# One whole add per step, in place of two interleaved halves, in the attention layers of a graph kernel

## The chip, the core and the metric

The program runs on one core of one Trainium2 chip. Its five engines work from instruction streams of their own: TensorE (PE, matrix products and transposes), VectorE (DVE, elementwise work and scans), ScalarE (ACT, activations and copies), GpSimd (POOL, which here issues the indirect DMAs that gather table rows) and SyncE (SP, which issues plain DMAs). They are held in step by semaphores. The metric is the device time of the whole program in microseconds (us), lower is better, given as the median of three runs.

## What is computed

Four graph layers are applied one after the other to 6250 nodes with 256 features and 100,000 edges, which are sorted by destination:

```python
edge_index = jnp.stack([src, dst])
h = jnp.maximum(_layernorm(x, axis=-1), 0.0)
x = x + _L0_gnn_ref(h, ..., src, dst, edge_weight)            # weighted sum over edges
h = jnp.maximum(_layernorm(x, axis=-1), 0.0)
x = x + _L1_gnn_ref(h, ..., src, dst, edge_type_16)           # 16 relations, gated
h = jnp.maximum(_layernorm(x, axis=-1), 0.0)
x = x + _L2_gnn_ref(h, ..., edge_index)                       # attention, softmax over all edges
h = jnp.maximum(_layernorm(x, axis=-1), 0.0)
x = x + _L3_gnn_ref(h, ..., edge_index)                       # attention, softmax per destination
```

The change touches the last two. Their core, in layer 3, is

```python
e = jax.nn.leaky_relu(a_src[src] + a_dst[dst], NEG_SLOPE)
e_max = jax.ops.segment_max(e, dst, num_segments=N)
e_exp = jnp.exp(e - e_max[dst])
denom = jax.ops.segment_sum(e_exp, dst, num_segments=N)
alpha = e_exp / (denom[dst] + 1e-16)
out = jax.ops.segment_sum(h[src] * alpha[:, :, None], dst, num_segments=N)
```

with 8 heads of 32 features. Layer 2 runs through the same function of the kernel with other scores, and keeps for each node eight more columns, from which the softmax over all edges is made afterwards.

## The kernel before

**Tiles.** Nodes lie in 49 tiles of 128. `agg` holds one row of `W` = 272 columns for each node in SBUF: 256 feature sums, 8 weight sums, and in layer 2 eight more columns. Edges come in steps of 128, one tile of nodes per step; `G` = 8 steps are a batch, and each attention layer has 104 batches. The loop body holds `U` = 4 batches: a pass. The first four and the last four batches are written out ahead of and behind the loop, so that the loop runs 24 passes.

**The way of a batch b**, in `attention_edges(layer)`:

- VectorE copies the source numbers into `index` (`look_up`, L1059): in layer 3 at the end of the batch's part b-3, in layer 2 in the middle of part b-5.
- GpSimd issues eight gathers of 128 table rows each into `rows` (L963), each with a register operation and semaphore increment ahead of it. A gather waits until the step's sum of four batches earlier is done.
- ScalarE waits until all eight have landed and packs the scores (`take_in`, L983, the first instruction behind that wait). Then it makes the one-hot matrices `S` (L991, L997) and in layer 3 `ST` (L995, L1001) in the same part.
- TensorE transposes the packed scores (L1240). VectorE runs running-maximum scans over them (L1067, L1074, then L1082, L1084, L1096, L1102 a part later), and forms the differences `z` (L1117 to L1121 in layer 2, L1129 to L1142 in layer 3).
- ScalarE takes the exponentials (L1022, L1023), VectorE multiplies the gathered rows by them (`weigh`, L1155 and L1157).
- TensorE multiplies each step's rows by its one-hot matrix into one of four PSUM banks (`sums`, L1280). VectorE adds the bank to the step's tile of `agg` (`add`, L1178), after having scaled the first step's tile by the growth of the maximum (L1169, L1171).

**Order.** Each engine's order is as the code has it; nothing reorders it. VectorE's part b is: `weigh` of batch b+1; `join_steps` of b+2 (L1082, L1084); adds of steps 0 and 1; `take_carried`; add 2; L1096; add 3; L1102; add 4; in layer 2 L1059; add 5; in layer 3 `take_scores` (L1149); adds 6 and 7; `differences` of b+2 with the first scans of b+3. ScalarE's part b is: exponentials of b+1 (L1022, L1023), L1017, L1008 to L1010, `take_in` of b+3 (L976, L979, then the wait for the gathers, L983), then the one-hots of b+3. TensorE's part b is: sums 0 to 3, the small transposes of b+2 (L1264), in layer 3 the score products of b+2 (L1249), sums 4 to 7, the transpose of the maxima (L1271), and L1240 of b+3.

**The add.** A step's add is two instructions, `halves`: columns 0 to 127, and 128 to the end `WL` (272 in layer 2, so 144 columns; 264 in layer 3, so 136). The semaphore `added` counts both. Each half waits for the same half of the step before, since the two steps may fall on the same tile; behind step 0's scaling the first half waits only for the first of three scaling instructions, the second for all. TensorE waits for both halves of step g-4 before it fills that bank again (L1279).

Of the kernel before, what the change touches and what calls it, by code (L numbers as in the profile page):

```python
# [15 lines left out]
ALU = mybir.AluOpType  # L16
# [5 lines left out]
N, E, F, R = 6250, 100000, 256, 16  # L22
# [7 lines left out]
G = 8  # L30
# [37 lines left out]
def freed(eng, sem, value):  # L68

    if not isinstance(value, int) or value > 0:  # L70
        eng.wait_ge(sem, value)
# [800 lines left out]
def attention_edges(nc, t, ins, layer):  # L872
# [14 lines left out]
    with ctx:  # L887
        def sb(n, shape, dt=F32):
            return ctx.enter_context(nc.sbuf_tensor(name + n, shape, dt))

        def bank(n):
            return ctx.enter_context(nc.psum_tensor(name + n, [P, 512], F32))
# [5 lines left out]
        HJ = H * J  # L898
        V = slice(F, F + H)
        WL = F + H if leaky else W  # L900
        halves = slice(0, F // 2), slice(F // 2, WL)
        stage = sb("stage", [P, U, G, FIELDS])
        S, ST = sb("S", [P, U, G, P]), sb("ST", [P, G * P], BF16)
        index = sb("index", [P, U, G], I32)
# [20 lines left out]
        p_sum = [bank(f"psum{i}") for i in range(4)]  # L925
# [5 lines left out]
        s = {n: sem(n) for n in names}  # L931
# [7 lines left out]
        with nc.Block() as block:  # L939
# [108 lines left out]
            def _(dve):  # L1048
# [110 lines left out]
                def add(it, u, tile, some):  # L1159

                    b = it * U + u
                    for g in some:
                        here = t["agg"][:, bass.ds(tile[g], 1), :].rearrange("p a f -> p (a f)")
                        if g == 0:
                            dve.wait_ge(s["scale_in"], b + 1)
                            freed(dve, s["added"], b * G * 2)
                            old = here[:, 0:F].rearrange("p (h c) -> p h c", h=H)
                            for heads in (slice(0, H // 2), slice(H // 2, H)):
                                nc.vector.tensor_tensor(old[:, heads], old[:, heads], scale[:, heads].unsqueeze(2).to_broadcast([P, H // 2, C]),  # L1169
                                                        ALU.mult).then_inc(s["old_scaled"], 1)  # L1170
                            nc.vector.tensor_tensor(here[:, V], here[:, V], scale[:, :], ALU.mult).then_inc(s["old_scaled"], 1)  # L1171
                        dve.wait_ge(s["sum_done"], b * G + (g + 1))
                        for k, cols in enumerate(halves):
                            if g == 0:
                                dve.wait_ge(s["old_scaled"], b * 3 + (1, 3)[k])

                            freed(dve, s["added"], (b * G + g) * 2 + (k - 1))
                            nc.vector.tensor_tensor(here[:, cols], here[:, cols], p_sum[g % 4][:, cols], ALU.add).then_inc(s["added"], 1)  # L1178

                def batch(it, u):  # L1180
                    b = it * U + u
# [53 lines left out]
            def _(pe):  # L1235
# [37 lines left out]
                def sums(it, u, some):  # L1273
                    b = it * U + u
                    if some[0] == 0:
                        pe.wait_ge(s["made"], b + 1)
                        pe.wait_ge(s["weighed"], b + 1)
                    for g in some:
                        freed(pe, s["added"], (b * G + (g - 3)) * 2)  # L1279
                        nc.tensor.matmul(p_sum[g % 4][:, 0:WL], S[:, u, g, :], rows[:, u, g, 0:WL], start=True, stop=True).then_inc(s["sum_done"], 1)  # L1280
                        if g != G // 2 - 1:
                            continue
                        if leaky and exists(b + 1):
                            pe.wait_ge(s["a_in"], b + 2)
                        nc.tensor.matmul(p_scale, S[0:1, u, 0, :], growth[:, u % 2, :], start=True, stop=True).then_inc(s["scale_done"], 1)
# [212 lines left out]
```

## Time and profile before

| | us |
|---|---|
| median of 3 runs | 6661.27 |
| lowest and highest run | 6660.91, 6666.33 |
| span of the profiled execution | 6663.7 |
| layer 2's edges, in the profiled execution, about | 3950 to 5120 |
| layer 3's edges, about | 5430 to 6600 |

The profiled execution is 2.4 us above the median. Busy shares over its whole span are PE 64%, PE weight loads 41%, DVE 59%, ACT 30% and POOL 61%, but they mix nine stages with different limits. For this change only the two attention stages count: from 3950 to 5120 us and from 5430 to 6600 us, together 2340 of 6664 us. In them a loop with a steady period runs, so that the question is what sets the period of one batch: one reads one batch instruction by instruction, with the idle time ahead of each instruction and what ended it, and then counts how regular the pattern is over the stage.

### The profile page before, as it was taken

How to read it: one execution, taken by the hardware profiler on the slowest of the kernel's cores; microseconds unless marked ns; L12 is line 12 of the kernel's file. 1: busy time of each engine (PE TensorE's matmuls, PEld its weight loads, DVE VectorE, ACT ScalarE, POOL GpSimd, SP SyncE). 2: the span in 40 equal slices, each digit the busy share in tenths (PEclk: the TensorE clock that was granted, in tenths of full speed). 3: DMA queues.
4: the chain of work that ended last, by engine and by line, in shares of the span. 5: the costliest groups of instructions: out<-in, count | busy, mean ns of one | idle time of the engine just before them, and what ended most of it. 6: DMA issues, size and time to landing. Idle time of an engine off the chain costs nothing. (4 is left out here: it accounts for less than half of the span.)

```text
span 6663.7 us, 87213 instructions
## 1 busy us (share of the span) xinstructions
PE 4289.9 (64%) x13609; PEld 2721.7 (41%) x13610; DVE 3955.7 (59%) x13629; ACT 1970.9 (30%) x5679; POOL 4069.8 (61%) x3386
## 2 busy tenths in 40 slices
PE   1655554545359998898989646666666246677664
PEld 1544444444224443333333324444444135555553
DVE  2444444444352223666666767777777868888888
ACT  0322222222112221000000134444443245666663
POOL 2588888888600001777777247777776047777773
PEclk9877777777679998555555677777777677777776
DMA  6677777777754443333333223333333134555553
GB/s 196 152 104 104 104 104 104 104 105 104 128 187 149 141 151 125 101 101 100 101 101 101 61 72 96 96 96 96 96 97 79 62 103 145 144 145 147 146 146 110
DMA packets 492510, 766.84 MB, mean 115 GB/s; under 512 B 69206, under 2 KB 383980, under 8 KB 492262
## 3 DMA queue, kind: packets, MB, share of 16 engines
q0 software_dynamic: 240736, 445.53, 32.0%
q1 hardware_dynamic: 251606, 319.83, 15.1%
q14 instruction: 155, 1.27, 0.1%
q8 instruction: 13, 0.21, 0.0%
HBM read 505.58 MB, written 265.39 MB: 116 GB/s over the span
## 5 line engine op out<-in xcount | busy, mean ns | idle before, releaser
L963 POOL DMA_INDIRECT a_rows<-head_table,a_index x1664 | 1889.6, 1136 | 539.9 <-issue 366.8
L732 POOL DMA_INDIRECT sums<-e_sums,e_index x832 | 1310.6, 1575 | 421.1 <-DMA sums<-e_sums,e_index 169.9
L801 POOL DMA_INDIRECT e_rows<-msg_table,e_index x832 | 831.7, 1000 | 1103.1 <-DVE e_index L814 851.2
L1280 PE MATMUL a_psum<-a_rows,a_S 128*128 128x272 f32 (+1 forms) x3328 | 1293.5, 553 | 75.7 <-DVE agg L1178 65.8
L865 PE MATMUL e_psum<-e_rows,e_S 128*128 128x256 f32 x1664 | 964.8, 691 | 149.3 <-DMA e_rows<-msg_table,e_index 112.8
L1280 PEld LDWEIGHTS a_psum<-a_rows,a_S 128*128 128x128 f32 x3328 | 870.2, 277 | 313.5 <-DVE agg L1178 107.4
L1178 DVE TENSOR_TENSOR agg<-agg,a_psum 128x128 f32 (+2 forms) x3328 | 804.6, 285 | 127.7 <-PE a_psum L1280 98.6
L694 PE MATMUL e_psm<-e_M,e_S 128*128 128x128 f32 x1664 | 383.6, 423 | 764.0 <-DVE e_unused L671 764.0
L865 PEld LDWEIGHTS e_psum<-e_rows,e_S 128*128 128x128 f32 x1664 | 408.1, 303 | 706.0 <-DMA e_rows<-msg_table,e_index 349.8
L608 PE MATMUL n_pm<-agg,n_hT 128*128 128x512 f32 x1568 | 687.8, 597 | 0.0
L694 PEld LDWEIGHTS e_psm<-e_M,e_S 128*128 128x128 f32 x1664 | 356.4, 325 | 804.9 <-issue 778.5
L845 DVE TENSOR_TENSOR agg<-agg,e_psum 128x128 f32 x1664 | 382.4, 284 | 297.7 <-PE e_psum L865 293.3
L681 DVE TENSOR_TENSOR e_index<-e_off,e_stage 128x8 int32<-128x8 f32 x104 | 18.0, 173 | 836.3 <-DMA sums<-e_sums,e_index 836.2
L991 ACT ACTIVATE a_S<-col_no,a_stage 128x128 f32<-128x128 f32 x1664 | 507.9, 388 | 0.0
L1157 DVE TENSOR_TENSOR a_rows<-a_rows 128x2048 f32<-128x2048 f32 x208 | 472.6, 2272 | 0.0
L1264 PE MATMUL a_bank_join<-ident,a_join_up 1*72 1x1 f32 x208 | 36.2, 174 | 656.4 <-DVE a_join_down L1084 656.4
L608 PEld LDWEIGHTS n_pm<-agg,n_hT 128*128 128x128 f32 x1568 | 295.3, 191 | 353.3 <-issue 353.3
L547 DVE TENSOR_TENSOR n_msg<-n_pm,n_gate 128x512 f32<-128x512 f32 x196 | 135.6, 692 | 493.4 <-PE n_pm L608 493.4
L700 PE MATMUL e_psum<-agg,e_SM 128*128 x1664 | 425.9, 414 | 0.1
L466 ACT ACT_TABLE_LOAD x3 | 3.8, 1283 | 1387.4 <-DVE n_var L525 1387.4
L983 ACT COPY a_turned<-a_rows 128x64 f32<-128x64 f32 x208 | 62.0, 298 | 1127.5 <-DMA a_rows<-head_table,a_index 1127.5
L713 ACT COPY e_SM<-e_psm 128x512 f32<-128x512 f32 x208 | 121.7, 585 | 923.7 <-PE e_psm L694 923.7
(207 smaller groups left out, 5741.0 us busy)
## 6 DMA issues: line engine op xcount, KB each, us to landing
msg_table<-n_msg SPq DMA_DIRECT2D x49, 2048.0 KB, 7.5
e_srow<-src_step SPq DMA_DIRECT2D x104, 512.0 KB
a_loc_row<-loc_step SPq DMA_DIRECT2D x104, 512.0 KB
a_rows<-head_table,a_index POOLq DMA_INDIRECT x1664
sums<-n_zero SPq DMA_DIRECT2D x4, 6400.0 KB, 41.1
f_part<-sums SPq DMA_DIRECT2D x28, 896.0 KB
sums<-e_sums,e_index POOLq DMA_INDIRECT x832
e_rows<-msg_table,e_index POOLq DMA_INDIRECT x832, 2.8
```

The costliest lines, as they stand in the source:

```text
L608: last = nc.tensor.matmul(pm[slot][:, :], hT[:, par, c, :], w[:, c, p * 2 * F:(p + 1) * 2 * F], start=c == 0, stop=c == 1)
L694: last = nc.tensor.matmul(p_sm[half][:, g % 4, :], S[:, u, g, :], M[:, u, g, :], start=True, stop=True)
L700: last = nc.tensor.matmul(p_sum[pair][:, g % 2, :], SM[:, u, g, :], t["agg"][:, bass.ds(tile[g], 1), 0:F].rearrange("p a f -> p (a f)"), s ...
L732: nc.gpsimd.indirect_dma_start(t["sums"][k][:, :], bass.IndirectOffsetOnAxis(ap=index[:, u, g:g + 1], axis=0), sums[:, u, g, :], None, com ...
L801: nc.gpsimd.indirect_dma_start(rows[:, u, g, :], None, t["msg_table"][:, :], bass.IndirectOffsetOnAxis(ap=index[:, u, g:g + 1], axis=0)).t ...
L845: nc.vector.tensor_tensor(row[:, cols], row[:, cols], p_sum[g // 2][:, g % 2, cols], ALU.add).then_inc(added, 1)
L865: last = nc.tensor.matmul(p_sum[g // 2][:, g % 2, :], S[:, u % 2, g, :], rows[:, u, g, :], start=True, stop=True)
L963: nc.gpsimd.indirect_dma_start(rows[:, u, g, 0:F + H], None, t["head_table"][:, :], bass.IndirectOffsetOnAxis(ap=index[:, u, g:g + 1], axi ...
L991: last = nc.scalar.activation(S[:, u, g, :], t["col_no"][:, :], ACT.Abs, bias=stage[:, u, g, LOC:LOC + 1], scale=-1.0)
L1157: nc.vector.tensor_tensor(feats, feats, rows[:, u, :, V].unsqueeze(3).to_broadcast([P, G, H, C]), ALU.mult).then_inc(s["weighed"], 1)
L1178: nc.vector.tensor_tensor(here[:, cols], here[:, cols], p_sum[g % 4][:, cols], ALU.add).then_inc(s["added"], 1)
L1280: nc.tensor.matmul(p_sum[g % 4][:, 0:WL], S[:, u, g, :], rows[:, u, g, 0:WL], start=True, stop=True).then_inc(s["sum_done"], 1)
```

## The change

In `add` the two halves become one instruction over all `WL` columns. It waits for the step's sum, for the whole of the preceding step's add, and for step 0 also for all three scaling instructions. `added` rises by one a step in place of two, and the three waits on it are rescaled. Nothing is moved, and no other engine's work is changed.

```diff
@@ attention_edges
-        halves = slice(0, F // 2), slice(F // 2, WL)
@@ add
                         if g == 0:
                             dve.wait_ge(s["scale_in"], b + 1)
-                            freed(dve, s["added"], b * G * 2)
+                            freed(dve, s["added"], b * G)
                             old = here[:, 0:F].rearrange("p (h c) -> p h c", h=H)
...
                         dve.wait_ge(s["sum_done"], b * G + (g + 1))
-                        for k, cols in enumerate(halves):
-                            if g == 0:
-                                dve.wait_ge(s["old_scaled"], b * 3 + (1, 3)[k])
-
-                            freed(dve, s["added"], (b * G + g) * 2 + (k - 1))
-                            nc.vector.tensor_tensor(here[:, cols], here[:, cols], p_sum[g % 4][:, cols], ALU.add).then_inc(s["added"], 1)
+                        if g == 0:
+                            dve.wait_ge(s["old_scaled"], b * 3 + 3)
+                        freed(dve, s["added"], b * G + g)
+                        nc.vector.tensor_tensor(here[:, 0:WL], here[:, 0:WL], p_sum[g % 4][:, 0:WL], ALU.add).then_inc(s["added"], 1)
@@ sums
-                        freed(pe, s["added"], (b * G + (g - 3)) * 2)
+                        freed(pe, s["added"], b * G + (g - 3))
```

The instruction stream of VectorE becomes shorter by it. In layer 3's loop body, step 2 with what follows it (ISA rows are waits, REGISTER_ALU rows work out a wait's value or an address) reads before:

```order
L1090 COPY a_carried<-a_bank_join 72x2
L1172 REGISTER_ALU
L71 ISA
L1178 ISA
L1178 TENSOR_TENSOR agg<-agg,a_psum 128x128
L1178 ISA
L1178 TENSOR_TENSOR agg<-agg,a_psum 128x136
L1096 SCALAR_TENSOR_TENSOR a_up<-a_new_dst,a_carried,a_bank_turn 72x128
```

and after, with line numbers one lower ahead of the add:

```order
L1089 COPY a_carried<-a_bank_join 72x2
L1171 REGISTER_ALU
L1175 ISA
L1175 TENSOR_TENSOR agg<-agg,a_psum 128x264
L1095 SCALAR_TENSOR_TENSOR a_up<-a_new_dst,a_carried,a_bank_turn 72x128
```

Six rows between the neighbours have become three. At the end of the same batch, where steps 6 and 7 stand ahead of `differences`, VectorE's stream now reads:

```order
L1148 TENSOR_REDUCE a_a<-a_bank_a 128x64
L1171 REGISTER_ALU
L1175 ISA
L1175 TENSOR_TENSOR agg<-agg,a_psum 128x264
L1171 REGISTER_ALU
L1175 ISA
L1175 TENSOR_TENSOR agg<-agg,a_psum 128x264
L1108 ISA
L1128 TENSOR_TENSOR a_z<-a_bank_top,a_a 128x64
```

Before, each of these two adds was the same six rows as above. Counted in the compiled program, each loop body of VectorE loses 68 instructions: layer 2's from 317 to 249 (instructions 1412 to 1728 of its program before, 1349 to 1597 after), layer 3's from 341 to 273 (2385 to 2725, and 2127 to 2399). TensorE's loses eight in the whole program, and the other engines' none.

## Rows read from the trace of the kernel before

**Rows 1.** The page's costliest groups, the row of the adds.

```profile
L1178 DVE TENSOR_TENSOR agg<-agg,a_psum 128x128 f32 (+2 forms) x3328 | 804.6, 285 | 127.7 <-PE a_psum L1280 98.6
```

**Rows 2.** Busy by stage: PE, PEld, DVE, ACT, POOL, then clock, DMA share, GB/s.

```profile
3950.00:5120.00 1170.00, 746.51 (x2391) 502.00 (x2391) 877.01 (x3285) 495.64 (x1891) 927.66 (x796) 0.74 0.36 96
5430.00:6600.00 1170.00, 816.43 (x3290) 608.12 (x3290) 999.62 (x3799) 709.01 (x2142) 900.27 (x808) 0.76 0.49 142
```

**Rows 3.** Timeline, layer 3, one batch: start, duration, instruction, [idle before it <- releaser].

```profile
6000.83 1.01 DVE L1178 TENSOR_TENSOR agg<-agg,a_psum 128x128 f32 x4
...
6002.89 0.30 ACT L983 COPY a_turned<-a_rows 128x64 f32<-128x64 f32 x1 [4.00 <-DMA a_rows<-head_table,a_index]
...
6006.03 0.49 DVE L1178 TENSOR_TENSOR agg<-agg,a_psum 128x128 f32 x2 [0.39 <-PE a_psum L1280]
...
6007.52 1.14 ACT L1001 ACTIVATE a_ST<-a_loc_row,ones 128x1024 bf16<-128x1024 f32 x1
...
6007.79 0.23 DVE L1142 TENSOR_TENSOR a_z<-a_z 128x72 f32<-128x72 f32 x1
...
6008.56 0.24 ACT L1022 ACTIVATE a_rows<-a_z 128x64 f32<-128x64 f32 x1
...
6008.93 0.16 DVE L1155 TENSOR_SCALAR a_growth<-a_z 1x8 f32<-1x8 f32 x1 [0.58 <-ACT a_z L1023]
...
6009.01 2.27 DVE L1157 TENSOR_TENSOR a_rows<-a_rows 128x2048 f32<-128x2048 f32 x1
...
6010.06 2.19 POOL L963 DMA_INDIRECT a_rows<-head_table,a_index  x1 [0.30 <-issue]
...
6014.11 0.30 ACT L983 COPY a_turned<-a_rows 128x64 f32<-128x64 f32 x1 [4.34 <-DMA a_rows<-head_table,a_index]
```

**Rows 4.** Timeline, layer 3, GpSimd alone, an irregular batch.

```profile
5576.99 3.25 POOL L963 DMA_INDIRECT a_rows<-head_table,a_index  x1 [0.30 <-issue]
5580.55 0.95 POOL L963 DMA_INDIRECT a_rows<-head_table,a_index  x1 [0.31 <-issue]
```

**Rows 5.** Timeline, layer 2, three batches.

```profile
4499.73 0.30 ACT L983 COPY a_turned<-a_rows 128x64 f32<-128x64 f32 x1 [6.84 <-DMA a_rows<-head_table,a_index]
...
4503.83 0.28 DVE L1155 TENSOR_SCALAR a_growth<-a_z 1x8 f32<-1x8 f32 x1 [2.31 <-ACT a_z L1023]
...
4504.43 2.74 POOL L963 DMA_INDIRECT a_rows<-head_table,a_index  x1 [0.30 <-issue]
...
4511.44 0.30 ACT L983 COPY a_turned<-a_rows 128x64 f32<-128x64 f32 x1 [6.77 <-DMA a_rows<-head_table,a_index]
...
4515.18 0.24 ACT L1022 ACTIVATE a_rows<-a_z 128x64 f32<-128x64 f32 x1
...
4516.70 0.16 DVE L1155 TENSOR_SCALAR a_growth<-a_z 1x8 f32<-1x8 f32 x1 [3.68 <-issue]
...
4517.50 2.38 POOL L963 DMA_INDIRECT a_rows<-head_table,a_index  x1 [0.30 <-issue]
...
4522.94 0.30 ACT L983 COPY a_turned<-a_rows 128x64 f32<-128x64 f32 x1 [6.55 <-DMA a_rows<-head_table,a_index]
...
4534.80 0.30 ACT L983 COPY a_turned<-a_rows 128x64 f32<-128x64 f32 x1 [6.56 <-DMA a_rows<-head_table,a_index]
```

**Rows 6.** The line L983 in each layer's steady stretch.

```profile
L983 ACT COPY a_turned<-a_rows x77: 296/298/301, 4206.1 to 5098.6; 128x64 f32<-128x64 f32 x77
...
L983 ACT COPY a_turned<-a_rows x90: 297/298/303, 5537.2 to 6544.1; 128x64 f32<-128x64 f32 x90
```

**Rows 7.** Waits of VectorE, layer 2 (4200 to 5100): us, times, longest.

```profile
DVE a_growth L1155 <- ACT a_z L1023: 128.1, 62, 3.5
DVE a_growth L1155 <- issue: 51.3, 14, 3.9
```

**Rows 8.** DMA queues, layer 2 (4200 to 5090): packets, MB, share.

```profile
q14 instruction: 95, 0.78, 0.4%
```

**Rows 9.** Waits of VectorE, layer 3 (5530 to 6550).

```profile
DVE a_growth L1155 <- ACT a_z L1023: 69.2, 87, 2.2
```

## The prediction

> **What bounds the kernel now.** The row of the adds names the prize: 3328 instructions of 285 ns, 805 us of busy VectorE [rows 1]. Whether it can be won depends on who is last, so I read next the busy time by stage: VectorE is busy for 877 of 1170 us in layer 2 and 1000 in layer 3 [rows 2]. No engine is full in either stage. Something runs in a ring, and a batch has to be read row by row.
>
> In layer 3 [rows 3] start at the packing of the scores (L983, 6002.89), which waits for gathered rows. ScalarE then runs its one-hots without a gap (the last, L1001, ends at 6008.66) and goes straight to the exponentials (L1022, 6008.56, the overlap being the engine's own pipeline). VectorE had its differences ready at 6007.79 + 0.23 = 6008.02, so it was 0.54 us early; its next work, L1155, shows 0.58 us of idle time ended by ScalarE. `weigh` runs from 6009.01 to 6011.28. The gather that starts inside it, at 6010.06, takes 2.19 us in place of the usual 0.95 [rows 4] and ends at 6012.25, 0.97 behind `weigh`. It is its batch's last; its rows land, and L983 starts at 6014.11, 1.86 later. The ring: 6.12 (L983 to `weigh`) + 2.27 + 0.97 + 1.86 = 11.22 us, which is also the distance of the two L983. No add of `agg` is in it. The mean over the stage is (6544.1 - 5537.2) / 89 = 11.31 [rows 6]; the rest is a few irregular batches as in [rows 4], where a gather begins exactly with `weigh` and takes 3.25 us, and a further one has to follow it. Each costs one gather's turn, 0.95 + 0.30 = 1.25 us; (11.31 - 11.22) x 89 / 1.25 is about 6 of them.
>
> In layer 2 [rows 5] the same ring holds, with ScalarE's chain shorter: L983 4499.73, `weigh`'s first instruction at 4503.83 after 2.31 us of idle time, a held gather from 4504.43 to 4507.17, two more gathers (2 x 1.25), the landing, L983 at 4511.44. In numbers 4.18 + 2.27 + 0.97 + 2.50 + 1.86 = 11.78 us. The next batch is different: the exponentials are there at 4515.18, but L1155 starts at 4516.70, after 3.68 us in which VectorE waited for nothing that the profile shows. Against a start 4.10 behind L983, as in the batch before, that is 4516.70 - 4511.44 - 4.10 = 1.16 us late. Yet this batch is shorter: 4511.44 to 4522.94 is 11.50, against 11.71 ahead of it and 11.86 behind. The reason is in the next row of GpSimd: the late `weigh` holds a later gather (4517.50, 2.38 us), and behind that only one gather of the batch is left, not two. The mean over the layer, (5098.6 - 4206.1) / 76 = 11.74 [rows 6], lies under the ring's 11.78 accordingly.
>
> **What the 3.7 us are.** They come 14 times in 900 us [rows 7], at VectorE's branch back to the head of its loop, and the stretch has 95 packets of instructions with 0.78 MB [rows 8], that is 8192 bytes each and five for each of some 19 passes of four batches. I read them as instruction code that is loaded again in every pass: at 64 bytes an instruction a packet is 128 instructions, and the loop's 317, from 1412 to 1728, touch the blocks from 1408, 1536, 1664 and by their last instruction 1728 a point at which one more is asked for. After the change the body is 249 instructions, 1349 to 1597, in three blocks at most. So the stall should go.
>
> The Trainium skill ("Runtime: NRT & Kernel Launch", section Instruction fetch mechanics) describes blocks of 256 instructions of which two are held, and a stall only for a branch whose target isn't in them. By it the 317-instruction body (1280 to 1791 in such blocks) would have fitted, there would be no reload before, and the stall of 3.68 us would stay whatever the adds do. The packets' 8192 bytes speak for the smaller block. With the stall left in place the sum below would lose its first term and be nearly the time before.
>
> **The change part by part.**
>
> *The adds themselves.* A whole add is not in the trace. From 128 columns at 285 ns [rows 1] and 2048 at 2272 [rows 3] a column costs 1.035 ns, so 264 columns take 285 + 136 x 1.035 = 426 ns. A pair of halves takes 0.49 us, and four in a row 1.01 [rows 3], so 0.50 a step. The new add waits for the whole one directly ahead of it, while a half waited for one with another instruction between; instructions that don't wait overlap by 0.08 us (L1155 into L1157). A step in a chain then costs between 0.43 - 0.08 and 0.43 + 0.16, the upper end an estimate at twice that overlap, since no row has such a pair; near step 0, where all three scalings must be done, I take 0.55, so 0.1 us later for steps 0 and 1 together. At the end of the batch step 6 waits 0.39 us for TensorE anyway (6006.03) and only what is behind the sum counts: one instruction less and a shorter tail, 0.15 us earlier. Over a batch: VectorE's differences come 0.15 us earlier, on top of 0.54 us of slack in layer 3 and 2.3 in layer 2. **On the path: nothing.** ScalarE's one-hots (layer 3) and the gathers (both) cover it. If that cover were gone the saving would be worth 0.15 x 208 = 31 us at most.
>
> *TensorE's waits for a free bank* come at the end of a step's add either way; they move by -0.06 to +0.1 us, inside the same slack: nothing.
>
> *The stall in layer 2.* It goes, and every batch becomes a regular one. By the ring each then takes 11.78 in place of a mean of 11.74: (11.78 - 11.74) x 100 = +4; by the rows' own late batch, 11.50 against the mean of its neighbours 11.78, it is 0.28 x 24 = +7. I take +5, and keep 0 to +8.
>
> *Irregular batches in layer 3.* The gather ahead of the held one starts 1.25 earlier than it, at 6008.81, which is 0.20 us ahead of `weigh`. If it slips by more than that, it is held in its place and the batch costs 1.25 more. VectorE's short operations on SBUF tiles, moved 0.15 us against the gathers, can delay one a little. Some 6 batches do it now. I take one more, +1.2, and keep -7 (none left) to +15 (twelve more).
>
> *The last four batches*, which no gather paces: 4 x 0.15 = -0.6.
>
> **Sum**, against the profiled span: 6663.7 + 5 + 1.2 - 0.6 = 6669.3. The profiled execution lies 2.4 above the median, so 6669.3 - 2.4 = **6667 us**, no change that can be told: a measurement of this kernel tells about 0.2%, 13 us. Own range: 6654 to 6685.
>
> **The rivals.**
>
> (a) *Faster: the stall's end pays in full.* If the late `weigh` delays its batch after all, 24 times 1.16 = 28 us go: 6633. For it: it is the only wait of VectorE that ends at no other engine. Against: 11.50 between the L983 around it, and 2.3 us of idle time ahead of each other `weigh`.
>
> (b) *Slower: the reload moves to layer 3.* Its loop now lies elsewhere (2127 to 2399, before 2385 to 2725). The way from `weigh` to `weigh` through VectorE is 11.22 - 0.58 = 10.64, so a pass would take 4 x 10.64 + 3.7 = 46.3 in place of 4 x 11.22 = 44.9: +1.4 x 24 = +34, so 6695. It decides as soon as the blocks touched by the loop are four; I count three before and after.
>
> (c) *Slower: many more held gathers in layer 3*, as above, if the 0.20 us are used up in one batch of eight: +15 or more, about 6680 to 6685.
>
> (d) *Slower: the chain of whole adds makes VectorE last in layer 3.* The place is the wait of each add for the one ahead. It decides from 0.54 / 8 = 0.07 us a step. At 0.15 it is 8 x 0.15 - 0.54 = 0.66 us x 104 = +69: 6730. Against: VectorE waited for ScalarE ahead of `weigh` in 87 of 90 batches [rows 9], and the steps that wait for TensorE swallow what the first ones lose.
>
> (e) *The stall isn't a reload and stays.* Then only the other terms are left: 6662.
>
> The Trainium skill ("SBUF — State Buffer", section Who interferes with whom) infers that a VectorE operation with two SBUF inputs doesn't hold up GpSimd's making of descriptors. The rows say otherwise: gathers of 2.19 to 2.74 us, each ending 0.8 to 1.0 behind `weigh`. By the page's inference these gathers would be ordinary, the ring would not close at this place, and rival (a) would gain; the measured rows decide.
>
> **How the numbers follow.** Forecast 0.66, (e) 0.08, (a) 0.09, (b) 0.04, (c) 0.08, (d) 0.05. The range has to hold 8 in 10: with the forecast, (e) and (c) it holds 0.82, so it goes from 6650 to 6688. Faster by over 0.2% is (a) and a little more: 0.10. Slower is (b), (c), (d) and the forecast's upper edge: 0.20. Within 0.2%: 0.70.
>
> **What would show it.** Right: no 3.7 us of "issue" ahead of L1154 in layer 2 and next to no instruction packets; L983 there at 11.8 without short batches; one add of about 0.43 us; in layer 3 the same 11.22 with a handful of irregular batches and more idle time ahead of L1154 (about 0.7). Wrong: a mean in layer 2 under 11.6 (then a), instruction packets in layer 3 (b), gathers over 3 us in one batch of eight (c), or differences ready behind ScalarE's one-hots (d).

## The result, and the profile after

| | before | after |
|---|---|---|
| median, 18 runs of each, on one chip | 6665.38 us | 6675.54 us |
| span of the profiled execution | 6663.7 us | 6674.6 us |
| VectorE instructions counted as busy | 13629 | 11965 |
| VectorE busy | 3955.7 us | 3881.1 us |

The ratio is 1.0016, 95% interval 1.0009 to 1.0023: 10 us slower, where +6 was forecast. The median lies inside the 0.2% that were called no change, the interval reaches a little over it. VectorE does 75 us less work and the kernel is a little slower.

The page's row of the adds, which answers [rows 1]:

```profile
L1175 DVE TENSOR_TENSOR agg<-agg,a_psum 128x272 f32 (+1 forms) x1664 | 709.9, 427 | 207.2 <-DVE agg L1175 102.3
```

Half as many instructions, 427 ns each (426 had been worked out). What is new is at the row's end: VectorE stood idle for 207 us ahead of adds, before 128, and what ended half of it is no longer TensorE but the add itself.

The packing of the scores, first layer 2, then layer 3, as in [rows 6] (times of the first and the last instruction in each stretch, and their count):

```profile
L982 ACT COPY a_turned<-a_rows x76: 296/296/298, 4204.8 to 5088.4; 128x64 f32<-128x64 f32 x76
...
L982 ACT COPY a_turned<-a_rows x90: 296/298/303, 5529.9 to 6543.5; 128x64 f32<-128x64 f32 x90
```

A batch of layer 2 takes 883.6 / 75 = 11.78 us (before 11.74), one of layer 3 1013.6 / 89 = 11.39 (11.31). VectorE's waits in layer 2, as in [rows 7]: idle time in all, times, longest:

```profile
DVE a_growth L1154 <- ACT a_z L1022: 178.2, 76, 2.5
```

The row with "issue", 51.3 us before, is gone, and the DMA view of 4200 to 5090 us has no instruction queue any more (95 packets before, [rows 8]). Instead VectorE waits for ScalarE ahead of every one of 76 `weigh`s, 2.3 us in the mean.

**Where the 10.9 us between the two spans lie**, measured from one packing (L983, after: L982) to another: layer 2 from its first to its last batch 1210.46 before and 1213.32 after, +2.9; from there to the first packing of layer 3 275.89 and 279.01, +3.1; layer 3 1167.89 and 1173.42, +5.5; behind it 84.74 and 85.42, +0.7; ahead of layer 2 1.3 less. Irregular batches in layer 3, counted as gathers over 2.95 us: 7 before, 12 after. These are differences of one profiled execution each; the runs below say how far other traces of the same code agree.

**The +3.1 is the drain.** When the last batches of layer 2 are added, no gather and no ScalarE chain paces VectorE. Timeline of VectorE, before (twelve halves merged into one row, so six steps) and after (one row a step):

```profile
5157.90 3.00 DVE L1178 TENSOR_TENSOR agg<-agg,a_psum 128x128 f32 x12
```

```profile
5161.22 0.44 DVE L1175 TENSOR_TENSOR agg<-agg,a_psum 128x272 f32 x1
5161.87 0.44 DVE L1175 TENSOR_TENSOR agg<-agg,a_psum 128x272 f32 x1 [0.21 <-DVE agg L1175]
5162.52 0.44 DVE L1175 TENSOR_TENSOR agg<-agg,a_psum 128x272 f32 x1 [0.21 <-DVE agg L1175]
```

A step of halves takes 3.00 / 6 = 0.50 us, a whole step 0.65: 0.44 of work and 0.21 in which nothing runs, since the next add waits for this one. The halves had no such hole, because half k waits only for the half that ran two instructions ago. From the layer's last packing to the end of its last add the traces have 25.72 us before and 29.41 after, 3.7 more. About 2.3 of it is the chain: the eight adds of each of the last two batches take 4.99 us in place of 3.98 and 4.00, and those of the batch ahead of them, between whose adds VectorE has other work, 5.13 in place of 4.88. Another 0.7 is the start of the three chains, which now wait for all of the scaling, and 0.7 a longer wait for ScalarE ahead of the last scaling (2.27 us for 1.54). The difference comes back in other traces: the stretch from layer 2's last packing to layer 3's first is 275.9 to 277.2 us in the four that have halves in layer 2 (before, runs 1, 5 and 7) and 278.3 to 280.5 in the seven with whole adds there (after, runs 2, 3, 4, 6, 8 and 9).

### The profile page after: what moved, and what is told of

It reads as the page before. It is cut to its first block and busy times, and to the rows that moved or that the text cites. A ratio compares the mean times of both kernels' runs of the same rounds, so it can differ in the third digit from the quotient of the medians.

```text
span 6674.6 us, 83503 instructions
## 1 busy us (share of the span) xinstructions
PE 4289.4 (64%) x13609; PEld 2711.2 (41%) x13610; DVE 3881.1 (58%) x11965; ACT 1965.5 (29%) x5679; POOL 4078.7 (61%) x3386
## 5 line engine op out<-in xcount | busy, mean ns | idle before, releaser
L962 POOL DMA_INDIRECT a_rows<-head_table,a_index x1664 | 1897.8, 1140 | 540.2 <-issue 356.0
L1277 PE MATMUL a_psum<-a_rows,a_S 128*128 128x272 f32 (+1 forms) x3328 | 1275.1, 546 | 83.2 <-DVE agg L1175 78.5
L1277 PEld LDWEIGHTS a_psum<-a_rows,a_S 128*128 128x128 f32 x3328 | 853.1, 271 | 320.0 <-DVE agg L1175 120.7
L1175 DVE TENSOR_TENSOR agg<-agg,a_psum 128x272 f32 (+1 forms) x1664 | 709.9, 427 | 207.2 <-DVE agg L1175 102.3
L982 ACT COPY a_turned<-a_rows 128x64 f32<-128x64 f32 x208 | 61.8, 297 | 1166.0 <-DMA a_rows<-head_table,a_index 1166.0
```

What stands on the lines that cost most here:

```text
L962: nc.gpsimd.indirect_dma_start(rows[:, u, g, 0:F + H], None, t["head_table"][:, :], bass.IndirectOffsetOnAxis(ap=index[:, u, g:g + 1], axi ...
L1175: nc.vector.tensor_tensor(here[:, 0:WL], here[:, 0:WL], p_sum[g % 4][:, 0:WL], ALU.add).then_inc(s["added"], 1)
```

## The experiments

Each ratio is against runs of the kernel before on the same chip. The edits of runs 2, 3, 6, 8, 9 and 10 are made on the changed kernel, the others on the kernel before. A difference between a run and the changed kernel, or between runs with different kernels before beside them, is therefore a difference of ratios. Each run has one profile.

**1. The stall taken away, the halves kept.** One instruction fewer ahead of layer 2's loop:

```diff
+                nc.gpsimd.memset(join_down[:, :], -BIG).then_inc(s["zeroed"], 1)
                 pool.wait_ge(s["rows_set"], 1)
...
-                nc.vector.memset(join_down[:, :], -BIG).then_inc(s["zeroed"], 1)
```

> The kernel before (halves), with one VectorE instruction fewer ahead of layer 2's loop: the fill of join_down is issued by GpSimd. By my reading this shifts the loop by one instruction, from 1412-1728 to 1411-1727, and the fifth instruction packet per pass, the one that is late, is not asked for: no 3.7 us stall, next to no instruction packets in layer 2. Theory (a late weigh costs its batch nothing, since it holds a later gather): the mean of a batch in layer 2 rises from 11.75 to 11.78, +3 us in all, within 0.1% of before. Rival (the stall's end pays in full): 24 x 1.16 = 28 us faster, 0.42%. If the stall is no reload: it stays, and nothing changes.

Measured: 6665.69 against 6660.33 us, 1.0007 (0.9998 to 1.0016). VectorE's waits in layer 2, 4200 to 5100:

```profile
DVE a_growth L1155 <- ACT a_z L1024: 184.0, 76, 2.6
```

No "issue", and no instruction packets in layer 2. So the stall is code that is loaded again, and whether it is depends on where a loop of 317 instructions begins, to a single instruction. Layer 2 from first to last batch takes 1215.2 us, 4.7 more than before; layer 3, in which nothing but the place of the code was changed, takes 2.2 more, so that much is scatter. The rival (a) of the prediction, 28 us faster, is refuted: to take away a 3.7 us halt of a busy engine gained nothing. That it costs some 5 us is what the profile shows; the measured ratio doesn't exclude zero.

**2. The stall put back under whole adds, first way.**

```diff
+                    if not leaky:
+                        for _ in range(17):
+                            dve.sem_inc(s["pad"], 1)
                     if exists(b + 1):
                         weigh(*ahead(it, u, 1))
```

> The changed kernel (whole adds), with 17 increments of an unused semaphore on VectorE ahead of each batch's weigh in layer 2, so that the loop has 317 instructions again and spans as many blocks as before. They lie where VectorE waits 2.3 us for ScalarE. Theory: the stall of 3.7 us comes back at every fourth batch, with some five instruction packets per pass, and the time goes down, not up, by some 3 us against the changed kernel, as every fourth batch becomes 0.2 shorter. Rival: +28 us. If blocks have nothing to do with it: no stall.

Measured: 1.0025 (1.0015 to 1.0034), where the changed kernel has 1.0016: not the 3 us less that I expected. The stall came back (94 instruction packets in layer 2), but the padding was itself in its way: the reloaded `weigh` starts 6.82 us behind the packing (mean over the stage), 2.6 late in place of 1.2, and the one behind it 1.5 late as well. The batches took 11.77 and 11.91 us. The expectation was wrong on the size of the delay; the run became useful with the next.

**3. The same, with no padding in the part that follows the branch** (the edit is shown against run 2).

```diff
-                        for _ in range(17):
+                        for _ in range((0, 23, 23, 22)[u]):
```

> The changed kernel with layer 2's loop padded to 317 instructions again, by semaphore increments on VectorE, but none of them in the part that follows the branch (0, 23, 23 and 22 in the four parts), so that the reloaded batch is late by the reload alone, about 1.2 us, where the first padding made it 2.6. Theory: every fourth batch of layer 2 is 11.6, a pass 47.0 in place of 47.13, 3 to 5 us faster than the changed kernel, so about +6 against before. Rival (a stall only costs): +28 us.

Measured: 6663.41 against 6663.76 us, 0.9999 (0.999 to 1.0008): the whole rise is gone. But it isn't the stall alone that gives it back. The gain over the changed kernel, about 11 us, is larger than the 3 to 5 expected, and in the profile layer 2 takes 1199.5 us, less than the 1210.5 of the kernel before: with the padding `weigh` comes late not only behind the stall but in the two batches after it as well. So this run doesn't separate the stall from other delays; it shows what delays of `weigh` do (ScalarE's packing, its distance is the batch; below it GpSimd's held gathers):

```profile
4504.80 0.30 ACT L982 COPY a_turned<-a_rows 128x64 f32<-128x64 f32 x1 [6.93 <-DMA a_rows<-head_table,a_index]
4516.21 0.30 ACT L982 COPY a_turned<-a_rows 128x64 f32<-128x64 f32 x1 [6.47 <-DMA a_rows<-head_table,a_index]
4527.34 0.30 ACT L982 COPY a_turned<-a_rows 128x64 f32<-128x64 f32 x1 [6.18 <-DMA a_rows<-head_table,a_index]
4539.45 0.30 ACT L982 COPY a_turned<-a_rows 128x64 f32<-128x64 f32 x1 [7.16 <-DMA a_rows<-head_table,a_index]
```

```profile
4510.68 2.29 POOL L962 DMA_INDIRECT a_rows<-head_table,a_index  x1 [0.30 <-issue]
4522.02 2.21 POOL L962 DMA_INDIRECT a_rows<-head_table,a_index  x1 [0.30 <-issue]
4532.05 3.00 POOL L962 DMA_INDIRECT a_rows<-head_table,a_index  x1 [0.30 <-issue]
```

Batches of 11.41, 11.13 and 12.11 us, with held gathers of 2.29, 2.21 and 3.00. GpSimd never rests here: between two gathers there are never more than 0.31 us. So a batch is 8 x 1.25 us and what `weigh` holds one gather up. That holds for both layers of every trace so far: before, the mean held gather of layer 3 is 2.26 us, and 10.0 + 2.26 - 0.95 = 11.31 is the mean batch. How long the hold is depends on where in `weigh` the gather begins. Means over layer 2, from the runs so far:

| `weigh` starts behind the packing | batch | held gather |
|---|---|---|
| 4.18 (after) | 11.78 | 2.71 |
| 4.60 (run 3, two behind the reload) | 12.06 | 2.99 |
| 5.06 (run 3, one behind the reload) | 11.25 | 2.22 |
| 5.20 (run 3, reloaded part) | 11.40 | 2.35 |
| 5.40 (before, reloaded part) | 11.60 | 2.55 |
| 6.82 (run 2, reloaded part) | 11.77 | 2.72 |

It is a sawtooth. The hold is longest where the gather begins with `weigh` (0.10 inside it in the last of the rows, 3.00 us) and shortest where it begins late inside it (0.88 in the one ahead, 2.21 us); a delay moves the gather's start against `weigh`, until the gather ahead of it is caught instead or, with more delay, the time is added. Where along the tooth a batch falls also depends on the batches ahead of it, so the start behind the packing alone doesn't give the hold (4.60 and 5.06 both follow late batches).

**4. Layer 2 alone.** Whole adds there, halves in layer 3.

```diff
-        halves = slice(0, F // 2), slice(F // 2, WL)
+        whole = layer == 2
+        cuts = (slice(0, WL),) if whole else (slice(0, F // 2), slice(F // 2, WL))
+        K = len(cuts)
...
-                            freed(dve, s["added"], (b * G + g) * 2 + (k - 1))
+                            freed(dve, s["added"], (b * G + g) * K + (0 if whole else k - 1))
```

> Whole adds in layer 2, halves in layer 3. Layer 3's loop of 341 VectorE instructions is then moved to 2190-2530 of the compiled program (before 2385-2725), where by my counting it asks for a packet of instructions three times in a pass, not twice, as layer 2's loop did before. Theory: layer 2 as in the changed kernel (mean 11.78, no stall, +3 us); in layer 3 a stall at the branch appears at every fourth batch, with about five instruction packets a pass, and costs up to 34 us, since weigh has only 0.58 us of slack there; less if the late weigh holds a later gather, as in layer 2. If position has nothing to do with it: no stall in layer 3, and +3 to +5 in all.

Measured: 6697.46 against 6663.76 us, 1.0048 (1.0033 to 1.0063), +34 us. Shorter code in layer 2 moved layer 3's loop to a place where it is loaded again, as counted. DMA queues of 5530 to 6550 us (before: no such row):

```profile
q14 instruction: 109, 0.89, 0.3%
```

and the row of `weigh`'s first instruction behind the branch, with the two gathers held in that and the next batch:

```profile
5628.70 0.16 DVE L1157 TENSOR_SCALAR a_growth<-a_z 1x8 f32<-1x8 f32 x1 [2.76 <-issue]
```

```profile
5629.01 2.87 POOL L965 DMA_INDIRECT a_rows<-head_table,a_index  x1 [0.30 <-issue]
5639.75 3.04 POOL L965 DMA_INDIRECT a_rows<-head_table,a_index  x1 [0.30 <-PE a_psum L1282]
```

Here the late `weigh` is paid for: layer 3 takes 1194.4 us, 26.5 more than before. This was rival (b), priced at +34 (its working gave the stage +1.4 x 24); it didn't happen in the change itself, where both loops got shorter together. Layer 2 and its drain were as in the changed kernel (1212.4 and 278.9).

**5. Layer 3 alone.** The same edit with `layer == 3`.

> Halves in layer 2 (stall kept, mean 11.75), whole adds in layer 3 (loop at 2322-2594, no third packet). Theory: +5 us against before, all in layer 3, by irregular batches (about 12 for 7), since VectorE's differences come 0.17 us earlier against the gathers and their two-input operation L1135 then starts more often 0.40 to 0.57 us behind a gather's start and lengthens it. Rival (the whole rise is layer 2's): 0 here.

Measured: 6667.73 against 6663.76, 1.0003 (0.9994 to 1.0012). Layer 3 takes 1170.4 us (+2.5), with 10 held gathers over 2.95 us; the stretch from layer 2's last packing is 275.9, as before. So of the 10 us the larger part is probably layer 2's, the lost stall and its own drain; the two intervals overlap.

**6 to 8. What makes a batch of layer 3 irregular.** In the changed kernel's trace, gathers and VectorE, a batch ahead of an irregular one and its `weigh`:

```profile
5634.32 1.06 POOL L962 DMA_INDIRECT a_rows<-head_table,a_index  x1 [0.31 <-PE a_psum L1277]
...
5634.82 0.27 DVE L1135 SCALAR_TENSOR_TENSOR a_z<-a_z 128x144 f32<-128x144 f32 x1
5635.02 0.36 DVE L1058 CAST a_index<-edges 128x8 int32 x1
...
5636.94 3.27 POOL L962 DMA_INDIRECT a_rows<-head_table,a_index  x1 [0.30 <-issue]
5636.95 2.27 DVE L1156 TENSOR_TENSOR a_rows<-a_rows 128x2048 f32<-128x2048 f32 x1
```

A gather took 1.06 us, its successors began 0.11 later, and the seventh began 0.01 ahead of `weigh` and was held for all of it. A gather of over 0.97 and up to 1.3 us is called lengthened below. I put the 1.06 down to the copy L1058 and moved it (run 6).

```diff
-                    if exists(b + 3):
-                        look_up(*ahead(it, u, 3))
                     dve.wait_ge(s["raised"], b * 2 + 2)
...
                     nc.vector.tensor_tensor(z[:, 0, :], z[:, 0, :], z[:, 1, :], ALU.subtract).then_inc(s["z_ready"], 1)
+                    if exists(b + 3):
+                        look_up(*ahead(it, u, 3))
```

> The changed kernel; in layer 3 the copy of the source numbers (L1058, one short VectorE instruction) stands behind the last difference in place of ahead of it, some 0.4 us later. In both traces a gather is longer than 0.95 us (up to 1.12) exactly where that copy starts 0.58 to 0.78 us behind the gather's start, and 11 of 12 irregular batches (gather of over 3 us) follow one batch behind such a gather. Theory: the copy now falls at 0.95 to 1.4, outside that stretch; irregular batches fall from 12 to 4 or fewer, and the time by about 10 us against the changed kernel, to about the kernel before. Rival (the irregular batches come from the adds' own place or from chance): 12 stay, no change.

Measured: 1.0019 (1.001 to 1.0028), no gain, and 34 gathers lengthened in layer 3 as ahead of the edit (33). The profile has 6 irregular batches, but the profiled execution is the fastest of the eleven, 6.8 us under their median, so that 6 isn't typical. The profile shows the copy (5790.67) outside of a lengthened gather:

```profile
5789.47 1.11 POOL L962 DMA_INDIRECT a_rows<-head_table,a_index  x1 [0.30 <-PE a_psum L1277]
...
5790.02 0.27 DVE L1135 SCALAR_TENSOR_TENSOR a_z<-a_z 128x144 f32<-128x144 f32 x1
...
5790.67 0.17 DVE L1058 CAST a_index<-edges 128x8 int32 x1
```

So it was not the copy. What both have is L1135, an operation with two SBUF inputs like `weigh`, which begins 0.50 and 0.55 us behind the gather's start. Over layer 3 (5530 to 6550 us) of the ten traces of before, after and runs 1 to 6, 8 and 9, all 160 gathers are lengthened in which this operation begins 0.40 to 0.55 us behind their start, and they end some 0.29 behind its end. Of 566 in which it begins at 0.60 or later, as here at 0.67, none is:

```profile
5800.96 0.95 POOL L962 DMA_INDIRECT a_rows<-head_table,a_index  x1 [0.30 <-issue]
...
5801.63 0.27 DVE L1135 SCALAR_TENSOR_TENSOR a_z<-a_z 128x144 f32<-128x144 f32 x1
```

The Trainium skill ("SBUF — State Buffer", section Who interferes with whom) says that a VectorE instruction with two SBUF inputs contends with a GpSimd instruction that reads SBUF; these rows agree, as far as a gather, which takes its row numbers from `a_index` in SBUF, is such an instruction. It infers that the making of descriptors isn't held up by `tensor_tensor`, which the gathers held by `weigh` speak against.

**Run 7**, the copy moved the other way under halves:

```diff
+                    if exists(b + 3):
+                        look_up(*ahead(it, u, 3))
                     dve.wait_ge(s["raised"], b * 2 + 1)
...
-                    if exists(b + 3):
-                        look_up(*ahead(it, u, 3))
```

> The kernel before (halves); in layer 3 the same copy stands one instruction earlier, 0.2 us, which is what the whole adds do to it. Theory: gathers lengthened by it and irregular batches rise as in the changed kernel, from 7 to about 12, and the time by some 6 us, without any change in the adds and with layer 2 as before. Rival: 7 stay, no change.

Measured: 6659.19 against 6660.33 us, 1.0 (0.9991 to 1.0009), 6 irregular gathers, though 38 were lengthened: the rival was right. **Run 8**, the differences held back under whole adds:

```diff
+                    for _ in range(3):
+                        dve.sem_inc(s["pad"], 1)
                     dve.wait_ge(s["a_in"], b + 1)
```

> The changed kernel; in layer 3 three semaphore increments stand on VectorE ahead of the differences, which hold them back by 0.1 to 0.2 us, about where they were with halves. Theory: gathers lengthened by L1135 fall from 33 to some 15, irregular batches from 12 to some 6, and the time by about 5 us against the changed kernel. Rival (VectorE's place doesn't matter): no change, or slower by what is added.

Measured: 1.001 (1.0001 to 1.0019), where the changed kernel has 1.0016: some 4 us faster, near the 5 expected, though the intervals overlap. 21 gathers were lengthened in place of 33 (some 15 expected), but still 10 were irregular (6 expected). Over the kernels with halves in layer 3 and no reload there the profiles show 7, 10 and 6 irregular gathers (before, runs 1 and 7), over those with whole adds 12, 11, 10, 10, 6, 10 and 14 (after, runs 2, 3, 5, 6, 8 and 9).

In these traces but run 9's, 77 of 82 irregular gathers had a lengthened one among the seven ahead of them; the other five lie in the first batches of the stage. In run 9's all 14 had one. So the two go together. That the one makes the other is argued from rows like those above and not shown: run 7 more than doubled the lengthened ones (38, the kernel before has 16) and had no more irregular ones, run 8 took a third of them away and left 10. Whole adds in layer 3 have some 2 to 3 more irregular batches a run than halves, or 3 us, in the mean; with one profile of each and a spread from 6 to 14 that is likely and not settled. The margin by which the seventh gather begins ahead of `weigh` is 0.18 us in the mean before and 0.13 after, because rows landed 1.85 us behind the last gather in place of 1.89. Why they do is open.

**9. A late `weigh` in every batch.** If the sawtooth is right, a delay in every batch of layer 2 is a gain.

```diff
                     dve.wait_ge(s["exp_done"], b * 2 + 2)
+                    if not leaky:
+                        for _ in range(9):
+                            dve.sem_inc(s["pad"], 1)
```

> The changed kernel; in layer 2 nine increments of an unused semaphore stand on VectorE between its wait for the exponentials and weigh, so that every weigh starts some 0.75 us later, 4.9 behind the packing of the scores in place of 4.18 (and twenty more ahead of layer 3's first batch, which only place its loop as in the changed kernel). Theory (GpSimd's gathers set the period, 8 x 1.25 us and what weigh holds one up; a later weigh holds a gather for less, since the gather begins later inside it): the held gather falls from 2.71 to some 2.2 us, the period from 11.78 to 11.25, and the time by some 50 us against the changed kernel, 40 against the kernel before. Rival (weigh is on the ring, so its delay adds to it): 11.78 + 0.75, +75 us.

Measured: 6631.16 against 6666.31 us, 0.9941 (0.9927 to 0.9955). The longest operation on the ring begins 0.9 us later in the mean, and 35 us are gained; layer 2 takes 1165.2 us, 48 less than in the changed kernel (50 expected). GpSimd and `weigh` in layer 2:

```profile
4510.85 0.95 POOL L962 DMA_INDIRECT a_rows<-head_table,a_index  x1 [0.30 <-issue]
4512.11 2.28 POOL L962 DMA_INDIRECT a_rows<-head_table,a_index  x1 [0.30 <-issue]
4514.69 0.95 POOL L962 DMA_INDIRECT a_rows<-head_table,a_index  x1 [0.31 <-issue]
```

```profile
4511.29 2.27 DVE L1159 TENSOR_TENSOR a_rows<-a_rows 128x2048 f32<-128x2048 f32 x1
```

This gather begins 0.82 us inside `weigh` (0.54 in the mean of the changed kernel) and takes 2.28 us. The mean batch is 11.31, against 10.0 + 2.23 - 0.95 = 11.28 from the mean held gather. A ring with fixed terms would have become longer by the delay.

**10. The hold taken away.** `weigh` reads the exponentials from PSUM.

```diff
+        p_exp = bank_top[:, P:P + HG]
...
-                    nc.scalar.activation(rows[:, u, :, V], z[:, 0, 0:HG].rearrange("p (g h) -> p g h", h=H), ACT.Exp).then_inc(s["exp_done"], 1)
+                    freed(act, s["weighed"], b)
+                    nc.scalar.activation(p_exp, z[:, 0, 0:HG], ACT.Exp).then_inc(s["exp_done"], 1)
                     nc.scalar.activation(z[0:1, 1, HG:], z[0:1, 0, HG:], ACT.Exp).then_inc(s["exp_done"], 1)
+                    nc.scalar.activation(rows[:, u, :, V], z[:, 0, 0:HG].rearrange("p (g h) -> p g h", h=H), ACT.Exp).then_inc(s["v_done"], 1)
...
+                    freed(dve, s["v_done"], b)
                     v = rows[:, u, :, V]
...
-                    nc.vector.tensor_tensor(feats, feats, rows[:, u, :, V].unsqueeze(3).to_broadcast([P, G, H, C]), ALU.mult).then_inc(s["weighed"], 1)
+                    nc.vector.tensor_tensor(feats, feats, p_exp.rearrange("p (g h) -> p g h", h=H).unsqueeze(3).to_broadcast([P, G, H, C]), ALU.mult).then_inc(s["weighed"], 1)
...
                         pe.wait_ge(s["weighed"], b + 1)
+                        pe.wait_ge(s["v_done"], b + 1)
```

> The changed kernel; ScalarE writes the exponentials a first time into a free part of the PSUM bank of the maxima, weigh reads them there, and a third activation writes them into rows for TensorE's sums, which wait for it. The arithmetic is the same. weigh then has one SBUF input, not two. Theory: no gather is held (none over 1.3 us), GpSimd's period falls to 8 x 1.25 = 10.0 us or to the next bound, in layer 3 VectorE's and TensorE's chain of about 10.6, and the kernel is 150 to 250 us faster (0.963 to 0.978). Rival 1 (weigh holds gathers whatever its inputs): no change, or slower by the third activation. Rival 2 (another engine is right behind): 11.0 and more in both layers, under 100 us.

Measured: 6398.6 against 6666.31 us, 0.9596 (0.9583 to 0.961), 268 us faster, beyond what was expected. The page's row of the gathers, and a `weigh` of layer 2 with the gathers that start inside it:

```profile
L963 POOL DMA_INDIRECT a_rows<-head_table,a_index x1664 | 1584.7, 952 | 571.3 <-issue 380.1
```

```profile
4512.79 2.27 DVE L1160 TENSOR_TENSOR a_rows<-a_rows,a_bank_top 128x2048 f32<-128x2048 f32 x1
```

```profile
4513.33 0.94 POOL L963 DMA_INDIRECT a_rows<-head_table,a_index  x1 [0.30 <-issue]
4514.58 0.95 POOL L963 DMA_INDIRECT a_rows<-head_table,a_index  x1 [0.30 <-issue]
```

`weigh` is as long as before, 2.27 us, and holds no gather any more: 952 ns in the mean, after 1140 in the changed kernel. In layer 3 some are still lengthened, the longest to 1.32 us. The period in layer 2 is 10.01 us, that of GpSimd's eight turns, in layer 3 10.40, where GpSimd now rests at times and ScalarE waits for the differences ahead of 48 of 74 exponentials. The ring that the prediction read is gone.

**11 and 12. The change in that regime.** The edit of run 10 on the kernel before, with halves: once with its loops placed so that nothing is loaded again (run 11), once as it falls (run 12). The placing:

```diff
+                for _ in range(50 if leaky else 70):
+                    dve.sem_inc(s["pad"], 1)
                 scan_last(0, 0)
...
+                if leaky:
+                    for _ in range(110):
+                        pe.sem_inc(s["turn_pace"], 1)
                 turn(0, 0)
```

> The kernel before (halves) with the exponentials read from PSUM as in the run before, its loops placed (by unused semaphore increments ahead of them, on VectorE and TensorE) so that none asks for a third packet a pass: no reload. Against the same with whole adds (6398.6 us) this is the change alone where no gather is held. Theory: layer 2 stays at the gathers' own 10.0 us; in layer 3 VectorE's differences are now what the exponentials wait for, so halves, 0.17 us later there, make a batch up to that much longer: 0 to +17 us. Rival (the adds' form is nowhere on the path): the same within 0.1%.

Measured: 6403.47 against 6661.5 us, 0.961 (0.9597 to 0.9623). Whole adds were 0.9596 on another chip: halves are 0.14% or 9 us behind, though the intervals overlap. In the profiles layer 3 takes 8.1 us more and layer 2 3.3 more. So where no gather is held, the whole adds are likely a small gain, and this was expected (0 to 17 us).

> The same without the placing: the kernel before with the exponentials in PSUM and nothing else. Layer 2's VectorE loop then asks for a third packet in every pass (1417-1737), and so does TensorE's loop in layer 3 (2775-3141). Theory: with no held gather to give it back, the stall of 3.7 us is paid for as far as VectorE's slack doesn't cover it: 24 x about 1 us in layer 2, and up to as much in layer 3 by TensorE, so +10 to +50 us against the placed one. Rival (the stall is covered, as it was before the change): no difference.

Measured: 6405.08 us, 0.9613 (0.96 to 0.9627): 2 us behind the placed one, which can't be told from nothing and is less than the +10 to +50 expected. Layer 2's loop was loaded again (97 packets from 4200 to 5090 us) and took 9.4 us more, where 24 had been expected. TensorE's loop in layer 3 was not: no instruction packet between 5530 and 6300 us, and layer 3 took 5.4 less, for which no run here has a cause. So the counting that holds for VectorE's loops fails for TensorE's, and what the stall costs with no held gather, some 9 us, rests on one profile.

## Why the prediction was right, and where it was off

- **What bounds the kernel**: right in what mattered, that no add of `agg` is on the path, and half read. Half of the instructions went, 75 us of busy time, and nothing of it came out in the steady loops. But the reading started from "no engine is full", and GpSimd is: its gathers follow each other 0.30 us apart without a rest in both layers, and that 0.30 isn't counted as busy. The batch is eight gathers' turns and one hold, 11.31 us in layer 3; `weigh` is in it only by the hold. The ring's sum comes to the same number, since everything keeps step with the gathers, but taken as it stands it makes a late `weigh` cost its delay, and run 9 gained 35 us by such delays. The prediction had seen this in one batch (a late `weigh` holds a later gather) and didn't carry it over to the bound.
- **The whole add's length**: 426 ns forecast, 427 measured. **Its place in a chain**: wrong. I bounded a step between 0.35 and 0.59 and took 0.55; it is 0.65, since the dependent add starts 0.21 us behind the end of the one ahead. The upper end had been taken as twice an overlap, for want of a row; that was too low. In the loops it is covered, as said. In the last batches of layer 2 it isn't: the term "the last four batches, -0.6" was a gain for an end of batch that comes earlier, and measured +3.1 there and +0.7 in layer 3.
- **The stall goes, and that costs**: right in kind and nearly in size: +5 forecast, +2.9 in the profile of after, +4.7 in that of run 1, which keeps the halves. One of its two workings was luck: the sum of 11.78 has layer 3's 0.97 and 1.86 us in it, while the batch's own rows give 0.99, 2.49 and 1.78 and so 11.71, by which the stall's end would have been a gain of 3. That 0.97 and 1.86 are the means in layer 2 as well, the trace of after shows. The other working, 0.28 us for each of 24 late batches, stands; over the stage it is 11.60 against 11.80, or 0.20 x 24 = 5.
- **Which loops are loaded again**: the forecast came true, the counting as written doesn't. In blocks of 128 that begin at multiples of 128, layer 3's loop before (2385 to 2725) touches four and not three, and by rival (b) it would have been loaded again; it wasn't. What fits all VectorE loops on record is the other half of the sentence, a point 64 behind such a border: 1412 to 1728, 1417 to 1737 and 2190 to 2530 contain three such points and are loaded again, 1411 to 1727, 1349 to 1597, 2385 to 2725, 2127 to 2399 and 2322 to 2594 contain one or two and are not. For TensorE's loop in run 12 it fails.
- **The page on it**: the prediction laid the Trainium skill's blocks of 256 instructions, of which two are held ("Runtime: NRT & Kernel Launch", section Instruction fetch mechanics), from 1280 on, and by that the stall would have stayed. The stall went, but the page isn't refuted by it: if its blocks begin at 1472, 1728, 2240 and 2496, that is 192 behind a multiple of 256, the same three loops touch three blocks and the other five touch two. The runs can't tell the two readings apart, and where a block begins in the loaded program none of them shows.
- **Irregular batches**: one more forecast (+1.2), five more in the profile (+5.5 in layer 3), within the bound of +15. The margin of 0.20 us was read rightly; the operation that lengthens gathers, L1135, was found only in run 6, and how much of the +5.5 is the adds' and how much is scatter stays open: layer 3 took 1165.4 to 1170.1 us in the three traces with halves and no reload, 1166.1 to 1175.9 in the seven with whole adds.
- **The sum**: +5.6 forecast, +10.2 measured. The drains were too low by 4.4 us and layer 3 by 4.3; layer 2's loop was 2.1 too high, and 1.3 went ahead of it. That the total came within 5 us is in part these errors against each other. The prediction also gives two ranges, 6654 to 6685 and 6650 to 6688; the time lies in both.
- **The rivals**: (a) refuted by run 1, (e) by the absent row; (b) didn't come with this change but does with half of it, at 26.5 us in layer 3 where its working had 34; (c) came in a small way; (d) did not, since VectorE's wait ahead of `weigh` in layer 3 stayed.

## What to carry to other kernels

Two dependent adds in a row cost their lengths and a gap (0.44 and 0.21 us here), a pair of interleaved halves 0.50 in all: count a chain by the distance of starts in a drained part of the trace, not by durations. An engine with a busy share of three quarters can be the bound: look at whether the gaps between its instructions are all alike. A steady loop can have an operation that blocks such an engine; then its phase counts, not its slack, and delays may pay. Whoever sees a transfer issue that is sometimes two to three times as long should look at what VectorE runs inside it and how many of its inputs are in SBUF, before shortening anything.

## What the hardware showed that I had not expected

- The same multiplication, 128 x 2048 elements in 2.27 us, holds an indirect DMA's issue (2.1 to 3.3 us for 0.95) when both inputs are in SBUF, and does not when one is in PSUM. That was worth 4% (run 10).
- The hold by a short operation with two SBUF inputs (0.27 us) depends on where it falls in the issue: from 0.40 to 0.55 us behind its start it lengthened all of 160, at 0.60 and later none of 566, between 0.30 and 0.40 none of 75, and from 0.15 ahead of the start to 0.20 behind it 21 of 22. Run 7, where it takes 0.29 us, has three exceptions: one lengthened at 0.61, two not between 0.40 and 0.50.
- Moving a loop of 317 instructions by one instruction takes away or brings back 95 packets of 8192 bytes in 890 us and a halt of 3.7 us per pass. In layer 3 the same halt costs 26.5 us; in layer 2 the traces without it are the longer ones, by 2 to 5 us.
